# The order of an attention prologue, with filler matmuls in two places

## The chip, the cores and the metric

One Trainium2 chip, all eight of its cores. TensorE (PE) multiplies matrices out of SBUF into PSUM, VectorE (DVE) and ScalarE (ACT) work on either memory, GpSimd (POOL) on SBUF alone, and SyncE (SP) issues the transfers. Each engine runs its own instructions in order and waits on semaphores. The time is that of one execution, in microseconds, of the slowest core; the figure for a kernel is the median of its runs. The profile is of one execution.

## What is computed

Two layers on `x` of 2 x 1024 tokens of 128 numbers. Each layer normalises, attends, adds, normalises, runs a mixture of eight experts (two chosen for each token) and adds. The change lies ahead of the first attention:

```python
x = x + _layernorm(_L0_attn_ref(_layernorm(x), W_qkv, b_qkv, W_out, b_out))
...
qkv = data @ W_qkv + b_qkv                       # 16 heads of 64
scores = einsum('nqhd,nkhd->nhqk', q, k)
attention = softmax(scores / sqrt(64), axis=3)
out = einsum('nhql,nlhd->nqhd', attention, v).reshape(n, l, 1024)
return out @ W_out + b_out
```

## The kernel before, in words

A core takes one batch row of 1024 tokens whole up to the second layer's linear attention, and a quarter of it after. Its tokens are eight tiles of 128, in four groups of two tiles (`XG`, `GROUPS`). The attention runs over eight pairs of heads, each in two halves of 512 queries; for each half the loop goes over eight key tiles: scores, exponential, weighing of the values, and beside it the maxima, keys, queries and values of what comes next. All of that order is written by hand: for every engine one function of the block lists its instructions, and semaphores tie them together.

Products in full float32 precision are made from a rounded leading part and a remainder (`_hi`, `_lo`), three matmuls in a chain. The keys that meet the scores are not the tokens' keys but a chain of differences between token groups, `xd`, so that the two score banks add up from tile to tile. The maxima use the plain leading keys `ka`.

The prologue (lines 499 to 541 on TensorE, 661 to 697 on ScalarE, 893 to 917 on VectorE, 972 to 982 on GpSimd) is what stands ahead of the loop `for n, (first, second, early, late) in enumerate(every)`:

- SyncE loads `x` in four transfers, one for each group, then the first pair's key and query weights (`load_pair`), then the value weights in two halves.
- VectorE: `x_stats(g)` takes statistics of group g (L737, L740); ScalarE's `root(g)` takes the square root (L571); `x_normal(g)` inverts it (L746) and normalises the two tiles (L748) into `xn`, which lies in the tile key_sum. TensorE's `turn_x(g)` transposes them into a half of a score bank (L297), ScalarE's `take_x(g)` copies the leading part (L576), VectorE's `x_rest(g)` makes the remainder (L754).
- GpSimd's `difference(d)` subtracts neighbouring groups (L958); TensorE's `turn_chain(d)` transposes the differences, ScalarE's `take_chain` copies them (L580), VectorE's `chain_rest` makes the remainder (L759). GpSimd also makes the remainders of the weights (`w_lo` L974, `rest_v_weights` L963) and of the first queries and keys (L969).
- TensorE's `project_hi(pv, 0, kc)` makes half kc of the keys for the maxima (L311), ScalarE's `keys_for_maxima` scales and stores them (L592) and raises `ka_ready`. `beside(("q", 0, c))` and `beside(("kd", 0, c))` project queries and chained keys into the bank `misc` (L316 to L318); ScalarE fetches them with `lead_q` (L597), `lead_k` (L605, L608) and `whole` (L615 to L620); the last raises `misc_free`, for which the next user of the bank waits (`take`).
- `find_first_max(i)`, i from 0 to 7, makes scores of one query tile against half of the keys (L338), in the bank `mx` where i is even and in `scores[0]` where it is odd; VectorE's `first_maximum(i)` reduces them (L769) and raises `first_free`, for which number i + 2 waits. `negate(0)` closes them (L780).
- `first_v(kt)`, kt from 0 to 7, projects the values of one key tile into a half of `scores[1]` (L322 to L324). Number kt waits until the copy of number kt - 2 is done. ScalarE copies 0 to 4 (L625), VectorE 5 to 7 (`fetch_v`, L764). ScalarE loads the table of its exponential (L685) ahead of its first copy.

`keep_warm(nc, m, bank, n)` (L77 to L82) issues n bf16 matmuls of 512 columns on the identity into a bank whose content nobody reads. The kernel before has 9 + 2 + 5 of them ahead of the first key projection. On each engine a wait holds everything that stands behind it in the list. In the text, maxima, value groups, copies and token groups are counted from the first: the third maximum is `find_first_max(2)`, the sixth value group `first_v(5)`.

Of the kernel before, what the change touches and what calls it, by code (L numbers as in the profile page):

```python
# [76 lines left out]
def keep_warm(nc, m, bank, matmuls):  # L77


    for _ in range(matmuls):  # L80
        nc.tensor.matmul(bank[:, 0:BANK], m.ident_bf[:, :], m.ident_bf[:, :].unsqueeze(1).broadcast_to([P, TILES, P]),  # L81
                         start=True, stop=True)  # L82
# [55 lines left out]
def attention(nc, m, s):  # L138
# [11 lines left out]
    with ExitStack() as ctx:  # L150
# [134 lines left out]
        def _(pe):  # L285
# [14 lines left out]
            def turn_x(g):  # L300
                pe.wait_ge(s["data_normal"], g + 1)
                turn(turned(g), xn, g).then_inc(s["data_turned"], 1)

            def turn_chain(d):
                pe.wait_ge(s["chain_normal"], 3 - d)
                if d == 2:
                    pe.wait_ge(s["ka_ready"], 2)
                turn(turned_chain(d), xd, d).then_inc(s["chain_turned"], 1)

            def project_hi(out, st, kc):  # L310
                return nc.tensor.matmul(out[:, :], w_hi[:, 1, :], xT_hi[:, C[kc]], start=True, stop=True)  # L311
# [14 lines left out]
            def first_v(kt):  # L326
                if kt == 0:
                    pe.wait_ge(s["wv_split"], 1)
                    pe.wait_ge(s["chain_lo"], 2)
                wait(pe, s["v_copied"], min(kt - 1, SCALAR_V))  # L330
                wait(pe, s["v_fetched"], kt - 1 - SCALAR_V)
                project_v(scores[1][:, kt % 2, :], kt, 0).then_inc(s["v_made"], 1)
# [9 lines left out]
            def find_first_max(i):  # L342
                kc, qt = divmod(i, TILES)
                wait(pe, s["first_free"], i - 1)
                if qt == 0:
                    pe.wait_ge(s["q_lead"], 1)
                    pe.wait_ge(s["ka_ready"], kc + 1)
                if i == 1:
                    pe.wait_ge(s["data_lo"], GROUPS // 2)
                max_pair(first_max(i), 0, qt, kc).then_inc(s["first_full"], 1)  # L350
# [116 lines left out]
            def beside(name):  # L467

                what = name[0]
                if what == "row":  # L470
                    shift_row(name[1])
                elif what == "sum":
                    sum_rows(name[1])
                elif what == "token_sum":
                    sum_tokens(name[1])
                elif what == "proj":
                    project_out(name[1])
                elif what == "bias_row":
                    pe.wait_ge(s["w_out_loaded"], 48)
                    out = take(name)  # L480
                    for st in range(PAIRS):
                        last = nc.tensor.matmul(out[0:1, 0:P], bv_cols[:, st:st + 1], w_out[:, st, :],
                                                start=st == 0, stop=st == LAST)
                    last.then_inc(s["misc_full"], 1)
                elif what == "bias_wide":
                    pe.wait_ge(s["bias_made"], 1)
                    out = take(name)
                    nc.tensor.matmul(out[:, 0:P], m.ones[0:1, :], bias_row[:, :], start=True, stop=True
                                     ).then_inc(s["misc_full"], 1)
                elif what == "v":  # L490
                    if name[1] == 0:
                        pe.wait_ge(s["wv_split"], 2)
                    project_v(take(name), name[1], 1).then_inc(s["misc_full"], 1)
                elif what == "ka":
                    pe.wait_ge(s["w_split"], name[1] + 1)
                    project_hi(take(name), name[1], name[2]).then_inc(s["misc_full"], 1)
                else:
                    project_qk(take(name), what, name[2]).then_inc(s["misc_full"], 1)
# [11 lines left out]
            pe.wait_ge(s["w_split"], 1)  # L510
            pe.wait_ge(s["data_lo"], 2)
            beside(("q", 0, 0))
            turn_x(3)
            find_first_max(0)
            find_first_max(1)
            pe.wait_ge(s["data_hi"], GROUPS)
            pe.wait_ge(s["ka_ready"], 1)
            project_hi(pv, 0, 1).then_inc(s["first_ka"], 1)
            pe.wait_ge(s["data_lo"], GROUPS)
            turn_chain(1)  # L520
            turn_chain(0)
            find_first_max(2)
            beside(("q", 0, 1))
            turn_chain(2)
            find_first_max(3)
            first_v(0)
            find_first_max(4)
            pe.wait_ge(s["chain_lo"], 3)
            beside(("kd", 0, 0))
            first_v(1)  # L530
            find_first_max(5)
            first_v(2)
            beside(("kd", 0, 1))
            find_first_max(6)
            first_v(3)
            first_v(4)
            find_first_max(7)
            for kt in range(SCALAR_V, KEY_TILES):
# [24 lines left out]
        def _(act):  # L563
# [4 lines left out]
            def root(g):  # L568
                act.wait_ge(s["data_var"], g + 1)
                tiles = slice(g * XG, (g + 1) * XG)  # L570
                nc.scalar.activation(rstd[:, tiles], mv[:, tiles, 1], ACT.Sqrt, bias=m.eps[:, 0:1]  # L571
                                     ).then_inc(s["data_root"], 1)

            def take_x(g):
                act.wait_ge(s["data_turned"], g + 1)
                nc.scalar.copy(xT_hi[:, group_cols(g)], turned(g)).then_inc(s["data_hi"], 1)  # L576

            def take_chain(k, d):
                act.wait_ge(s["chain_turned"], k + 1)
                nc.scalar.copy(xT_hi[:, chain_cols(d)], turned_chain(d)).then_inc(s["chain_hi"], 1)  # L580

            def split_weights(st):

                act.wait_ge(s["pair_loaded"], st * 32 + 32)
                nc.scalar.copy(w_hi[:, :, :], w_raw[:, :, :]).then_inc(s["w_hi_ready"], 1)

            def split_v_weights(c):
                act.wait_ge(s["wv_loaded"][c], 16)
                nc.scalar.copy(wv_hi[:, C[c]], wv_raw[:, C[c]]).then_inc(s["wv_hi_ready"], 1)

            def keys_for_maxima(ps, st, kc):
                return nc.scalar.activation(ka[st % 2][:, C[kc]], ps[:, :], ACT.Identity, bias=b_qk[:, st, 1:2])  # L592
# [71 lines left out]
            root(0)  # L664
            root(1)
            take_x(0)
            take_x(1)
            root(2)
            split_weights(0)
            act.wait_ge(s["first_ka"], 1)  # L670
            keys_for_maxima(pv, 0, 0).then_inc(s["ka_ready"], 1)
            root(3)
            take_x(2)
            lead_q(("q", 0, 0))
            take_x(3)
            whole(("q", 0, 0))
            act.wait_ge(s["first_ka"], 2)
            keys_for_maxima(pv, 0, 1).then_inc(s["ka_ready"], 1)
            take_chain(0, 1)
            take_chain(1, 0)  # L680
            split_v_weights(0)
            lead_q(("q", 0, 1))
            whole(("q", 0, 1))
            take_chain(2, 2)
# [38 lines left out]
        def _(dve):  # L723
# [10 lines left out]
            def x_stats(ch, g):  # L734
                dve.wait_ge(s["x_loaded"][g], 16)
                for t in range(g * XG, (g + 1) * XG):
                    last = nc.vector.bn_stats(stats[:, t, :], m.x[:, t, :])  # L737
                ch.link(last)
                for t in range(g * XG, (g + 1) * XG):
                    last = nc.vector.bn_aggr(mv[:, t, :], stats[:, t, :])  # L740
                last.then_inc(s["data_var"], 1)

            def x_normal(ch, g):
                dve.wait_ge(s["data_root"], g + 1)
                tiles = slice(g * XG, (g + 1) * XG)
                ch.link(nc.vector.reciprocal(rstd[:, tiles], rstd[:, tiles]))  # L746
                for t in range(g * XG, (g + 1) * XG):
                    last = nc.vector.tensor_scalar(xn[:, t, :], m.x[:, t, :], mv[:, t, 0:1], rstd[:, t:t + 1],  # L748
                                                   ALU.subtract, ALU.mult)
                last.then_inc(s["data_normal"], 1)  # L750

            def x_rest(g):
                dve.wait_ge(s["data_hi"], g + 1)
                nc.vector.tensor_tensor(xT_lo[:, group_cols(g)], turned(g),  # L754
                                        xT_hi[:, group_cols(g)].bitcast(F32), ALU.subtract).then_inc(s["data_lo"], 1)
# [139 lines left out]
            ch = Chain(dve, s["data_dve"])  # L895
# [3 lines left out]
            x_normal(ch, 1)  # L899
            x_stats(ch, 2)  # L900
            x_rest(0)
            x_normal(ch, 2)
            x_rest(1)
            x_stats(ch, 3)
            x_normal(ch, 3)
            x_rest(2)
            first_maximum(0)
# [1080 lines left out]
```

## Time and profile before

| | us |
|---|---|
| median of 3 runs | 505.69 |
| the runs | 504.81 to 506.46 |
| the profiled execution, its own time | 503.66 |
| its span, on the slowest core (core 5) | 501.9 |
| spans of the eight cores | 496.4 to 501.9 |
| TensorE busy on core 5 | 467.2 (93%) |
| GpSimd, VectorE, ScalarE busy on core 5 | 315.0, 287.9, 263.5 |

The span runs from a core's first instruction to its last; the time of the execution also holds what lies around it. Busy times are sums over the whole span and say little on a prologue of 30 us; that is read from the order of time and from windows. A window's clock is the granted clock of TensorE as a share of full speed: 1.00 is 2.4 GHz, 0.50 is 1.2 GHz. The eight cores run the same instructions on their own data, and their profiles are all in the trace.

### The profile page before, as it was taken

The numbers are of one execution on the slowest core, as the hardware profiler recorded it, in microseconds if no ns is written. First come the engines' busy times: TensorE is split into PE (matmuls) and PEld (weight loads), VectorE is DVE, ScalarE is ACT, GpSimd is POOL, SyncE is SP. The second block draws the span as 40 slices with busy tenths as digits, with TensorE's granted clock in tenths as the row PEclk, the third lists the DMA queues.
The fourth block names the chain that finished last, engine by engine and source line by source line (L and its number), as shares of the span: only waits on it lengthen the run. The fifth ranks groups of instructions, "written<-read, shape, count | busy, mean of one in ns | idle before, by whom it ended". The sixth has DMA issues, their size and how long they took to land. (4 is left out here: it accounts for less than half of the span.)

```text
span 501.9 us, 7264 instructions; the slowest of 8 cores (496.4 to 501.9 us)
## 1 busy us (share of the span) xinstructions
PE 467.2 (93%) x2681; PEld 245.8 (49%) x2681; DVE 287.9 (57%) x525; ACT 263.5 (53%) x401; POOL 315.0 (63%) x181
## 2 busy tenths in 40 slices
PE   7999999999999999999999999999995699958995
PEld 3554445455454554544444544544552454514795
DVE  5665565556456565565755675566248445494533
ACT  4645655655555555464554555545436565352554
POOL 3347786968778988878979779797754923000000
PEclk9599999999999999999999999999996799979998
DMA  4100000201010010123001001000006600000000
GB/s 114 33 12 0 2 23 12 59 1 33 2 42 23 12 30 2 32 49 34 26 8 33 23 0 35 2 21 23 1 1 163 173 0 1 2 0 1 0 2 11
DMA packets 30935, 13.06 MB, mean 26 GB/s; under 512 B 17450, under 2 KB 27828, under 8 KB 30900
## 3 DMA queue, kind: packets, MB, share of 16 engines
q1 hardware_dynamic: 30900, 12.60, 10.7%
q8 instruction: 21, 0.34, 0.3%
q14 instruction: 14, 0.11, 0.1%
HBM read 12.34 MB, written 0.19 MB: 25 GB/s over the span
## 5 line engine op out<-in xcount | busy, mean ns | idle before, releaser
L1006 POOL TENSOR_TENSOR key_sum<-key_sum,probs 128x1024 f32<-128x1024 f32 (+1 forms) x96 | 223.5, 2328 | 45.6 <-ACT probs L636 36.1
L786 DVE TENSOR_REDUCE maxima<-mx 128x2 f32<-128x1024 f32 x120 | 147.0, 1225 | 118.3 <-PE mx L338 118.3
L636 ACT ACTIVATE probs<-scores 128x1024 f32<-128x1024 f32 x128 | 124.4, 1024 | 76.0 <-PE scores L384 63.7
L405 PE MATMUL pv<-probs,v 128*64 128x512 f32 x512 | 123.8, 605 | 0.0
L338 PE MATMUL mx<-ka,q_hi 64*128 64x512 f32 x248 | 63.7, 510 | 1.0 <-DVE maxima L786 1.0
L405 PEld LDWEIGHTS pv<-probs,v 128*64 128x64 f32 x512 | 31.1, 136 | 54.7 <-issue 50.1
L384 PE MATMUL scores<-q_hi,kd_hi 64*128 64x512 f32 x256 | 54.2, 419 | 0.0
L384 PE MATMUL scores<-q_hi,kd_lo 64*128 64x512 f32 x256 | 50.7, 391 | 0.0
L384 PE MATMUL scores<-q_lo,kd_hi 64*128 64x512 f32 x256 | 50.5, 389 | 0.0
L338 PEld LDWEIGHTS mx<-ka,q_hi 64*128 64x128 f32 x248 | 23.5, 186 | 44.5 <-issue 23.0
L1006 POOL TENSOR_TENSOR key_sum<-probs 128x1024 f32<-128x1024 f32 (+1 forms) x16 | 36.8, 2299 | 10.4 <-ACT probs L636 10.4
L81 PE MATMUL C_half<-ident_bf 128*128 128x512 bf16 x63 | 20.3, 469 | 8.1 <-ACT rstd_half L1033 8.0
L642 ACT COPY raw<-pv 128x512 f32<-128x512 f32 x16 | 9.4, 587 | 35.1 <-PE pv L405 35.1
L384 PEld LDWEIGHTS scores<-q_hi,kd_lo 64*128 64x128 f32 x256 | 24.3, 184 | 5.6
L384 PEld LDWEIGHTS scores<-q_lo,kd_hi 64*128 64x128 f32 x256 | 24.2, 185 | 5.2
L384 PEld LDWEIGHTS scores<-q_hi,kd_hi 64*128 64x128 f32 x256 | 24.4, 186 | 3.8 <-ACT probs L636 0.8
L990 POOL TENSOR_TENSOR heads_out<-raw,inv_sum 128x512 f32<-128x512 f32 x14 | 17.9, 1279 | 9.2 <-DMA inv_sum<-inv_sums 9.2
L656 ACT CAST shift<-misc 128x512 bf16<-128x512 f32 x16 | 9.4, 587 | 24.1 <-PE misc L357 24.1
L316 PE MATMUL misc<-xT_hi,w_hi 128*128 128x512 f32 x32 | 16.5, 516 | 0.0
L81 PEld LDWEIGHTS C_half<-ident_bf 128*128 128x128 bf16 x63 | 7.0, 117 | 19.2 <-ACT rstd_half L1033 10.6
L440 PE MATMUL misc<-w_out,heads_out 128*128 128x128 f32 x112 | 16.2, 288 | 0.0
L440 PEld LDWEIGHTS misc<-w_out,heads_out 128*128 128x128 f32 x112 | 13.6, 191 | 4.5 <-issue 4.5
(339 smaller groups left out, 654.4 us busy)
## 6 DMA issues: line engine op xcount, KB each, us to landing
inv_sum<-inv_sums SPq DMA_DIRECT2D x28, 128.0 KB, 2.9
w_raw<-in_L_ffn_W_dram SPq DMA_DIRECT2D x8, 256.0 KB, 6.1
w<-in_L_ffn_W_dram SPq DMA_DIRECT2D x8, 256.0 KB, 7.0
w_raw<-in_L_attn_W_qkv_dram SPq DMA_DIRECT2D x8, 128.0 KB, 2.1
sum_cols<-row_sum SPq DMA_DIRECT2D x56, 1.0 KB, 1.7
x<-in_L_attn_data_dram SPq DMA_DIRECT2D x4, 128.0 KB, 2.9
probs<-in_L_attn_W_qkv_dram SPq DMA_DIRECT2D x2, 256.0 KB, 5.2
w_out<-in_L_attn_W_out_dram SPq DMA_DIRECT2D x1, 512.0 KB
```

Of the source, the lines that this page charges most:

```text
L81: nc.tensor.matmul(bank[:, 0:BANK], m.ident_bf[:, :], m.ident_bf[:, :].unsqueeze(1).broadcast_to([P, TILES, P]), start=True, stop=True)
L316: nc.tensor.matmul(out[:, :], w_hi[:, j, :], xT_hi[:, cols], start=True, stop=False)
L338: last = nc.tensor.matmul(out[:, h, :], q_hi[st % 2][HALF[h], tok], ka[st % 2][HALF[h], C[kc]], start=True, stop=True)
L384: last = nc.tensor.matmul(out[:, h, :], keys[b][HALF[h], tok], queries[b][HALF[h], C[c]], start=restart and part == 0, stop=not restart an ...
L405: last = nc.tensor.matmul(pv[HALF[h], :], v[:, kt, cols], probs[:, u % RING, h, :], start=kt == 0, stop=kt == KEY_TILES - 1)
L440: last = nc.tensor.matmul(out[:, tok], heads_out[:, tok], w_out[:, half // 2, :], start=True, stop=True)
L636: nc.scalar.activation(probs[:, u % RING, :, :], scores[u % 2][:, :, :], ACT.Exp, scale=HD ** -0.5).then_inc(s["exp_done"], 1)
L642: nc.scalar.copy(raw[:, :], pv[:, :]).then_inc(s["raw_ready"], 1)
L656: nc.scalar.copy(shift[:, :], got(name)[:, :]).then_inc(s["misc_free"], 1)
L786: nc.vector.tensor_reduce(maxima[:, i // 2, :, i % 2], mx[:, :, :], X, ALU.max).then_inc(s["mx_free"], 1)
L990: nc.gpsimd.tensor_tensor(heads_out[:, :], raw[:, :], inv_sum[:, :], ALU.mult).then_inc(s["normalised"], 1)
L1006: nc.gpsimd.tensor_tensor(key_sum[half % 2][:, heads, :], old, probs[:, u % RING, heads, :], ALU.add).then_inc(s["keys_added"], 1)
```

## The change

On TensorE, three fillers stand behind the first query projection and three behind the second half of the keys; the third maximum moves ahead of the key differences' turns, and each later value group moves one place earlier against the maxima, with the second key projection behind the seventh maximum. On ScalarE two roots and the first half of the value weights move earlier. On VectorE the statistics of the last group move ahead of the second remainder, and the third normalising behind it.

```diff
@@ TensorE @@
             beside(("q", 0, 0))
+            pe.wait_ge(s["ka_ready"], 1)
+            keep_warm(nc, m, pv, 3)
             turn_x(3)
             find_first_max(0)
             find_first_max(1)
             pe.wait_ge(s["data_hi"], GROUPS)
-            pe.wait_ge(s["ka_ready"], 1)
             project_hi(pv, 0, 1).then_inc(s["first_ka"], 1)
+            keep_warm(nc, m, take(("q", 0, 1)), 3)
+            find_first_max(2)
             pe.wait_ge(s["data_lo"], GROUPS)
             turn_chain(1)
             turn_chain(0)
-            find_first_max(2)
             beside(("q", 0, 1))
+            find_first_max(3)
             turn_chain(2)
-            find_first_max(3)
             first_v(0)
+            first_v(1)
             find_first_max(4)
             pe.wait_ge(s["chain_lo"], 3)
             beside(("kd", 0, 0))
-            first_v(1)
+            first_v(2)
             find_first_max(5)
-            first_v(2)
+            first_v(3)
+            find_first_max(6)
             beside(("kd", 0, 1))
-            find_first_max(6)
-            first_v(3)
             first_v(4)
             find_first_max(7)
@@ ScalarE @@
             take_x(0)
+            root(2)
             take_x(1)
-            root(2)
             split_weights(0)
+            root(3)
             act.wait_ge(s["first_ka"], 1)
             keys_for_maxima(pv, 0, 0).then_inc(s["ka_ready"], 1)
-            root(3)
             take_x(2)
...
             keys_for_maxima(pv, 0, 1).then_inc(s["ka_ready"], 1)
+            split_v_weights(0)
             take_chain(0, 1)
             take_chain(1, 0)
-            split_v_weights(0)
             lead_q(("q", 0, 1))
@@ VectorE @@
             x_stats(ch, 2)
             x_rest(0)
+            x_stats(ch, 3)
+            x_rest(1)
             x_normal(ch, 2)
-            x_rest(1)
-            x_stats(ch, 3)
             x_normal(ch, 3)
             x_rest(2)
             first_maximum(0)
```

## Rows read from the trace of the kernel before

**Rows 1.** The cores' spans and mean granted TensorE clock; cores 2, 3, 5, 7.

```profile
core 2: 497.0 us, clock 0.972
core 3: 499.2 us, clock 0.960
...
core 5: 501.9 us, clock 0.963
...
core 7: 499.5 us, clock 0.961
```

**Rows 2.** Order of time, ScalarE (start, length, work): first loop exponentials; cores 2, 3, 5, 7.

```profile
28.45 1.95 ACT L636 ACTIVATE probs<-scores 128x1024 f32<-128x1024 f32 x2 [0.77 <-PE scores L390]
...
28.47 1.95 ACT L636 ACTIVATE probs<-scores 128x1024 f32<-128x1024 f32 x2 [0.77 <-PE scores L390]
...
33.28 1.03 ACT L636 ACTIVATE probs<-scores 128x1024 f32<-128x1024 f32 x1 [0.77 <-PE scores L390]
...
29.23 1.95 ACT L636 ACTIVATE probs<-scores 128x1024 f32<-128x1024 f32 x2 [0.78 <-PE scores L390]
```

**Rows 3.** Windows (busy PE, PEld, DVE, ACT, POOL; clock; DMA), 14 to 16: cores 2, 5.

```profile
14.00:16.00 2.00, 1.79 (x9) 0.95 (x7) 2.00 (x4) 1.61 (x4) 1.13 (x1) 1.00 0.53 78
...
14.00:16.00 2.00, 1.87 (x7) 1.11 (x7) 1.95 (x4) 1.10 (x3) 0.39 (x1) 0.50 0.53 80
```

**Rows 4.** Order of time, TensorE of core 5, 7 to 18 us; in brackets, idle before.

```profile
7.30 1.24 PE L81 MATMUL pv<-ident_bf 128*128 128x512 bf16 x5
...
11.61 0.44 PE L297 MATMUL scores<-ident,key_sum 128*128 128x128 f32 x2 [0.82 <-DVE key_sum L748]
...
14.13 1.11 PE L297 MATMUL scores<-ident,key_sum 128*128 128x128 f32 x4 [0.99 <-DVE xT_lo L754]
```

**Rows 5.** Order of time on core 2: TensorE (four), ScalarE (five), VectorE (one).

```profile
10.63 0.44 PE L297 MATMUL scores<-ident,key_sum 128*128 128x128 f32 x2 [0.52 <-DVE key_sum L748]
...
13.15 0.66 PE L297 MATMUL scores<-ident,key_sum 128*128 128x128 f32 x4 [0.98 <-DVE xT_lo L754]
...
16.19 0.50 PE L322 MATMUL scores<-wv_hi,xT_hi 128*128 128x512 f32 x1 [0.40 <-POOL wv_lo L963]
...
19.10 0.50 PE L338 MATMUL scores<-ka,q_hi 64*128 64x512 f32 x2
...
11.38 0.69 ACT L615 ACTIVATE probs<-misc,b_qk 128x512 f32<-128x512 f32 x1
...
14.16 0.63 ACT L589 CAST wv_hi<-probs 128x512 fp32r<-128x512 f32 x1
...
16.72 1.28 ACT L685 ACT_TABLE_LOAD   x1
...
18.12 0.57 ACT L625 COPY v<-scores 128x512 f32<-128x512 f32 x1
...
19.83 1.31 ACT L625 COPY v<-scores 128x512 f32<-128x512 f32 x2
...
25.05 1.28 DVE L764 COPY v<-scores 128x512 f32<-128x512 f32 x2
```

**Rows 6.** Tile x on core 5: issues of its transfers, and time to landing.

```profile
L261 SPq DMA_DIRECT2D x<-in_L_attn_data_dram x4: 387/420/429, 0.7 to 2.1; - x4
...
DMA to landing us min/median/max: 2.3/2.9/3.7
```

**Rows 7.** Order of time, VectorE and GpSimd: core 5 (two rows), core 2 (two).

```profile
8.30 1.08 DVE L748 TENSOR_SCALAR key_sum<-x,row_sum 128x128 f32<-128x128 f32 x2
...
8.57 0.73 POOL L974 TENSOR_TENSOR w_lo<-w_raw,w_hi 128x256 fp32r<-128x256 f32 x1 [1.31 <-ACT w_hi L585]
...
7.40 0.60 DVE L748 TENSOR_SCALAR key_sum<-x,row_sum 128x128 f32<-128x128 f32 x2
...
8.37 0.73 POOL L974 TENSOR_TENSOR w_lo<-w_raw,w_hi 128x256 fp32r<-128x256 f32 x1 [1.57 <-ACT w_hi L585]
```

**Rows 8.** Windows of core 3, 375 to 390 us.

```profile
375.00:390.00 15.00, 9.48 (x24) 3.54 (x24) 13.80 (x51) 7.59 (x21) 10.60 (x18) 0.50 0.82 233
```

## The prediction

> **What bounds the kernel now.** First the view of the cores: the time is that of the slowest one, core 5 with 501.9 us [rows 1]. A core's time splits at its first exponential, where the attention loop begins. That start is 28.45 us on core 2, 28.47 on core 3, 29.23 on core 7 and 33.28 on core 5 [rows 2]; what is left of each span is 468.5, 470.7, 470.3 and 468.6. So the rest does not shrink where the start is late: the loop gives nothing back, and a prologue that is 1 us shorter on a core ends that core 1 us earlier. Core 5 is the slowest because of its prologue, though the longest rest is on core 3.
>
> Why core 5 starts late is seen in the windows of all cores and in TensorE's order of time. In 14 to 16 us core 5 has half the clock (0.50, the 1.2 GHz level) and core 2 has 1.00 [rows 3]. Four of the eight cores stand there as core 2 does, four below 1.00 as core 5. Ahead of the fall TensorE of core 5 stood still for 0.82 us, until the last row group was normalised, and for 0.99 us, until the fourth remainder, which VectorE makes only behind the first maximum [rows 4]. Core 7 lost no clock there; it starts 4.05 us before core 5, and I take that as the price of one low stretch.
>
> **The change, part by part.** All of it is in the prologue; the loop and what follows are untouched.
>
> Fillers in the first pause: three bf16 matmuls of 512 columns. Five of them take 1.24 us [rows 4], the last one overlapping what follows by some 0.2, so 0.21 each and 0.63 together. TensorE of core 5 is idle from 10.79 (11.61 less 0.82, [rows 4]) and can issue from about 10.65, so they end at 11.28. The key scaling for which they wait follows at once on the first key projection on ScalarE and is over by then; behind that wait only the turn and the first maxima are queued. They cost nothing where the last row group is normalised later than their end, at most 0.63 elsewhere.
>
> The last group's statistics ahead of the second remainder, and the roots ahead of the copy and of the key scaling: the four input transfers are issued by 2.1 us and land within 3.7 [rows 6], by 5.8; VectorE reaches these statistics at about 7.3 and does not wait. The last normalising then waits for no root. On core 5 it ends between 10.2 and 10.8 (the later where GpSimd's key difference holds it) instead of just ahead of 11.61, so the turn starts behind the fillers at 11.28: 0.3 gained there, and the same on core 7, whose prologue is like it up to the fall. On core 2 the turn was at 10.63 behind a pause of 0.52 [rows 5], the fillers end there too: nothing gained.
>
> The price of that move: on core 2 the third normalising goes from 7.40 [rows 7] to about 8.05, behind the statistics and the remainder. On core 5 its two tiles take 1.08 us instead of 0.60, because the second starts inside GpSimd's weight remainder of 0.73 us that begins at 8.57; on core 2 this begins at 8.37, so the moved tiles now meet it [rows 7]. A tile that starts before it is free, one that starts inside is held: 0 to 0.48 us on cores like 2 and 3. I take 0.2, as the computed start of the second tile (8.3) lies beside the edge. The Trainium skill, "SBUF — State Buffer", section Who interferes with whom, says that a VectorE instruction in a two-port mode and a GpSimd instruction exclude one another, and the later one blocks. By that rule, with GpSimd first, the hold would be whole and the sum below 501.7 instead of 501.4; core 5's row agrees with it.
>
> Fillers and the third maximum in the second pause: these fillers wait for `misc_free`, which ScalarE gives at 12.07 on core 2 (11.38 plus 0.69, [rows 5]), and end at 12.8. The third maximum needs the first one's bank, free at 12.8, and issues for 0.44 until 13.27. The turns of the key differences started at 13.15 behind a 0.98 pause [rows 5] and now start 0.1 later; the query projection behind them starts 0.3 earlier, as the maximum no longer lies between. The pause is gone.
>
> The value weights ahead of the chain's copies: their cast of 0.63 goes from 14.16 [rows 5] to 12.8, into ScalarE's idle time; its transfer was there without a wait. The chain's copies, queued behind it, are reached at 13.4, before they are due. GpSimd's remainder moves up by 1.4 us, so the first value group, which waited for it until 16.19 [rows 5], starts at 15.4 behind the chain's last turn: 0.8 earlier.
>
> Values one place earlier: this 0.8 does not reach the end. The second value group, now ahead of the fifth maximum, runs freely; the third waits for ScalarE's first value copy, which stands behind the table load of 1.28 at 16.72 and came at 18.12 [rows 5]. The load moves up by 0.3 with the query projection, so the copy starts at 17.83 and the third group at 18.46. The sixth maximum, at 19.10 before [rows 5], is then at 19.26. The fourth group waits for the second copy (19.83 before [rows 5], now 19.74) until 20.38, and the sixth for the fourth copy until 24.36, since the last key projection now stands behind the seventh maximum. TensorE stops for about 0.5 us there, twice. VectorE's fetch of the sixth group, at 25.05 before [rows 5], is late by up to 0.35 and the rest of the queue with it. Bounds for this reorder on a core at full clock: 0.6 gained, if the copies come faster than I place them, and 0.6 lost; I take 0.2 lost.
>
> **The sum.** Cores like 2 and 3: 28.47 + 0.2 + 0.2 = 28.9. Cores like 5 and 7: 29.23 - 0.3 + 0.2 = 29.1, if the clock holds. The slowest is core 3 with 28.9 + 470.7 = 499.6 (core 7: 29.1 + 470.3 = 499.4). Around the span lie 503.66 - 501.9 = 1.8 us, so 501.4, which is 2.3 under the profiled execution. The median of the runs is 2.0 above that execution: 33.28 + 470.7 + 1.8 = 505.8 is what comes out when a late core also has the long rest, so the median already holds that draw, and without late cores no such sum exists. I keep 501.4, 4.3 under the median.
>
> **The rivals.**
> *The clock still falls on some core.* For it: the change leaves a pause of 0.4 behind the first key projection and opens the two of 0.5. Against it: core 2 had pauses of 0.52 and 0.98 within 3 us [rows 5] and kept 1.00. A low stretch costs up to 4.05; on the core with the longest rest that is 29.1 + 2 to 4 + 470.7 + 1.8 = 503.6 to 505.6. Chance 0.12. The Trainium skill, "TensorE: Matmul & The Clock Gate", section A second HAM failure mode, tells of a kernel whose frequent short stops between groups of matmuls let the clock swing; no row here shows it for stops as short as these.
> *The fillers are not what decides.* Cores 2 and 5 had pauses nearly alike ([rows 4, 5]) and only one fell, so something beside the pauses has a part, and fillers of this size may not reach it. Then late cores stay with 0.3 less, and the median is 505.4. Against it: the fall comes right behind the two pauses. Chance 0.07.
> *Slower.* The new stops let the clock fall later and on every core, and the low stretch reaches into the loop, where TensorE is busy throughout. A stretch like the tail's on core 3, whose 15 us from 375 to 390 are all at 0.50 [rows 8], would cost half of that, 7.5 us: 28.9 + 7.5 + 470.7 + 1.8 = 508.9. It decides from a loss of 5.8 on the core with the longest rest. Against it: the two stops are 4 us apart, less idle time than core 2 bore at full clock. Chance 0.03.
>
> **How the numbers follow.** The forecast has 0.78, the rivals 0.12, 0.07 and 0.03. Low end 500.0: the reorder gains 0.6 instead of losing 0.2, no hold, and a longest rest of 470.3. High end 504.2: with the hold and the reorder's loss whole 502.1, and above that the lower third of the first rival. About 0.3% (1.5 us) is what a measurement of this kernel can tell from no change, so faster means under 504.2. Faster: the forecast and a third of the first rival, 0.82; slower 0.03; same the rest, 0.15.
>
> **What would show it.** Right: granted clock 1.00 from 10 to 30 us on all eight cores, starts between 28.3 and 29.5, rests of 467 to 471, and TensorE waiting for ScalarE's copies ahead of the third, fourth and sixth value group. A 0.50 in any core's 10 to 30 us shows the first or the second rival, one that reaches beyond 30 us the slow one. Wrong in size: starts under 28 or over 30 at full clock, or a median above 504.2.

## The result and the profile after

The changed kernel takes 502.69 us, the median of 20 runs, against 505.46 for the kernel before beside it: the ratio is 0.9948, 95% interval 0.9931 to 0.9965. That is faster by 2.8 us, more than the bound of 0.3%, and 1.3 us above the forecast of 501.4. The profiled execution took 502.84. The ratios, here and below, leave out the few executions in which half of the cores ran at a lower clock, and are not the quotients of the medians beside them.

The cores' spans and clocks of the changed kernel, against [rows 1]; core 2 is now the slowest, core 4 the fastest:

```profile
core 2: 500.9 us, clock 0.972
...
core 4: 497.0 us, clock 0.973
core 5: 499.3 us, clock 0.973
```

Its first loop exponentials on ScalarE, in order of time (start, length, work), on cores 2, 4 and 5, against [rows 2]:

```profile
28.84 1.95 ACT L638 ACTIVATE probs<-scores 128x1024 f32<-128x1024 f32 x2 [0.78 <-PE scores L390]
...
28.65 1.95 ACT L638 ACTIVATE probs<-scores 128x1024 f32<-128x1024 f32 x2 [0.78 <-PE scores L390]
...
29.11 1.95 ACT L638 ACTIVATE probs<-scores 128x1024 f32<-128x1024 f32 x2 [0.78 <-PE scores L390]
```

Core 5 starts 4.17 us before its start in [rows 2]. All eight starts lie between 28.65 (core 4) and 29.23 (core 0); before, core 5's was 33.28. The late cores are gone, and so is what made them late: the window of 10 to 30 us of the changed kernel (busy PE, PEld, DVE, ACT, POOL; clock; DMA), here cores 2 and 5, which answer to [rows 3]:

```profile
10.00:30.00 20.00, 18.74 (x93) 10.38 (x92) 15.45 (x22) 14.20 (x29) 8.59 (x8) 1.00 0.19 41
...
10.00:30.00 20.00, 18.73 (x92) 10.53 (x91) 15.73 (x21) 14.06 (x28) 8.85 (x8) 1.00 0.19 38
```

The granted clock is 1.00 here, and in the same window of the six other cores. TensorE of core 2 in order of time (in brackets the idle time ahead, and its releaser), against [rows 5]; line numbers behind line 512 are two higher than before:

```profile
9.39 0.44 PE L297 MATMUL scores<-ident,key_sum 128*128 128x128 f32 x2 [0.65 <-DVE key_sum L750]
...
10.37 0.82 PE L81 MATMUL pv<-ident_bf 128*128 128x512 bf16 x3
11.03 0.38 PE L297 MATMUL scores<-ident,key_sum 128*128 128x128 f32 x2
...
12.46 0.82 PE L81 MATMUL misc<-ident_bf 128*128 128x512 bf16 x3
13.21 0.50 PE L338 MATMUL mx<-ka,q_hi 64*128 64x512 f32 x2
13.64 0.66 PE L297 MATMUL scores<-ident,key_sum 128*128 128x128 f32 x4
...
15.56 0.48 PE L322 MATMUL scores<-wv_hi,xT_hi 128*128 128x512 f32 x1
...
20.48 0.50 PE L322 MATMUL scores<-wv_hi,xT_hi 128*128 128x512 f32 x1 [0.46 <-ACT v L627]
...
24.42 0.50 PE L322 MATMUL scores<-wv_hi,xT_hi 128*128 128x512 f32 x1 [0.53 <-ACT v L627]
```

The pauses of 0.52 and 0.98 [rows 5] have fillers in them and no idle time in brackets. From 9 to 25 us three stops are left: 0.65 at the third token group's turn, 0.46 and 0.53 at the fourth and the sixth value group. The last two wait for value copies of ScalarE; a table load stands ahead of the first copy, and what each stop comes from is tried below:

```profile
16.59 1.28 ACT L687 ACT_TABLE_LOAD   x1
...
18.00 0.57 ACT L627 COPY v<-scores 128x512 f32<-128x512 f32 x1
...
23.76 1.09 ACT L627 COPY v<-scores 128x512 f32<-128x512 f32 x2
```

**Where the missing 1.3 us are.** The slowest core is core 2: 28.84 of start, 500.9 - 28.84 = 472.1 of rest, 502.84 - 500.9 = 1.9 around the span. The start is as forecast, the rest is 1.4 above the 470.7 that the sum took. Core 4 has a rest of 497.0 - 28.65 = 468.4, core 5 one of 499.3 - 29.11 = 470.2. Two windows in which these three differ, from 352 to 362 us and from 450 to 458 us, in the order of cores 2, 4 and 5:

```profile
352.00:362.00 10.00, 9.35 (x54) 5.27 (x52) 2.73 (x5) 3.03 (x4) 6.14 (x4) 0.83 0.01 2
...
450.00:458.00 8.00, 6.69 (x33) 4.71 (x31) 2.15 (x13) 3.14 (x8) 0.00 (x0) 0.79 0.00 0
...
352.00:362.00 10.00, 9.38 (x72) 5.98 (x72) 4.22 (x9) 4.46 (x5) 6.76 (x6) 1.00 0.01 2
...
450.00:458.00 8.00, 7.11 (x44) 4.44 (x44) 1.54 (x5) 1.27 (x4) 0.00 (x0) 1.00 0.00 0
...
352.00:362.00 10.00, 9.40 (x56) 5.05 (x52) 3.05 (x5) 3.12 (x4) 5.94 (x4) 0.83 0.01 2
...
450.00:458.00 8.00, 6.69 (x41) 4.11 (x39) 2.57 (x15) 3.15 (x8) 0.00 (x0) 1.00 0.00 0
```

Core 2 is low in both, core 5 in the first, core 4 in neither, and their rests stand 1.8 to 1.9 apart. ScalarE's table loads behind each of the two windows, first on core 2, then on core 4, show where the time went:

```profile
374.92 1.28 ACT L722 ACT_TABLE_LOAD   x1
465.62 1.28 ACT L1696 ACT_TABLE_LOAD   x1
...
372.60 1.28 ACT L722 ACT_TABLE_LOAD   x1
461.71 1.28 ACT L1696 ACT_TABLE_LOAD   x1
```

Core 2 is 2.32 late against core 4 at the first and 3.91 at the second; ahead of the windows it was 0.70 late (348.05 against 347.35 on L658) and 2.28 (437.48 against 435.20 on L1035). So each of the two stretches cost it 1.6 us. Core 5 lost 1.5 in the first and nothing in the second. They lie beyond anything the change touches; no run was made to move them.

The slowest core gained far more than the average one: over the executions that the ratios use, the slowest core's span fell by 2.7 us (503.28 in the kernel before, beside the first four experiments, to 500.58) and a core's mean span by 0.8 (499.64 to 498.83).

### The profile page after: what moved, and what is told of

The parts are those of the page before. It is cut to its first block and busy times, and to the rows that moved or that the text cites. A ratio compares the mean times of both kernels' runs of the same rounds, so it can differ in the third digit from the quotient of the medians.

```text
span 500.9 us, 7275 instructions; the slowest of 8 cores (497.0 to 500.9 us)
## 1 busy us (share of the span) xinstructions
PE 465.3 (93%) x2687; PEld 245.1 (49%) x2687; DVE 289.1 (58%) x525; ACT 263.1 (53%) x401; POOL 314.9 (63%) x181
## 5 line engine op out<-in xcount | busy, mean ns | idle before, releaser
L81 PE MATMUL C_half<-ident_bf 128*128 128x512 bf16 x63 | 19.0, 441 | 9.4 <-ACT rstd_half L1035 9.2
L384 PEld LDWEIGHTS scores<-q_hi,kd_hi 64*128 64x128 f32 x256 | 24.4, 187 | 3.9 <-issue 1.7
L992 POOL TENSOR_TENSOR heads_out<-raw,inv_sum 128x512 f32<-128x512 f32 x14 | 17.9, 1280 | 6.4 <-DMA inv_sum<-inv_sums 6.3
L658 ACT CAST shift<-misc 128x512 bf16<-128x512 f32 x16 | 9.4, 586 | 23.5 <-PE misc L357 23.5
```

The costliest lines, as they stand in the source:

```text
L384: last = nc.tensor.matmul(out[:, h, :], keys[b][HALF[h], tok], queries[b][HALF[h], C[c]], start=restart and part == 0, stop=not restart an ...
L992: nc.gpsimd.tensor_tensor(heads_out[:, :], raw[:, :], inv_sum[:, :], ALU.mult).then_inc(s["normalised"], 1)
```

## The experiments

The theory was that a clock that falls behind TensorE's two pauses makes the late cores; the rivals were that the moves do the work, not the fillers, and that the reorder costs something of its own. The fillers alone, the kernel without them, the normalising order of before and the later table load stood beside a kernel before of 505.15, the other four beside one of 505.64. A core "fell" where its granted clock went to 0.50 between 10 and 30 us; such counts are of the one execution that was profiled.

**The fillers alone.** The kernel before with both sets of fillers and their waits, nothing moved:

```diff
             beside(("q", 0, 0))
+            pe.wait_ge(s["ka_ready"], 1)
+            keep_warm(nc, m, pv, 3)
             turn_x(3)
...
-            pe.wait_ge(s["ka_ready"], 1)
             project_hi(pv, 0, 1).then_inc(s["first_ka"], 1)
+            keep_warm(nc, m, take(("q", 0, 1)), 3)
```

> The kernel before with the six fillers alone, none of the moves. Theory (the fillers hold TensorE's clock and the moves give little): granted clock 1.00 from 10 to 30 us on all eight cores, starts of the loop between 28.4 and 29.6 us, time 502.3 to 503.3, the same as the changed kernel within 0.3%. Rival (the gain is from the moves, which shorten the pauses): some cores still fall to 0.50 as in the kernel before and start at 30.7 to 33.3, time 504.5 to 506.

Measured: 502.96, ratio 0.9957 (0.9941 to 0.9974). The clock is 1.00 from 10 to 30 us on all eight cores, the starts 28.37 to 29.54. TensorE of core 5 in this kernel, where before it stood still for 0.82 and 0.99 [rows 4]:

```profile
11.71 0.44 PE L297 MATMUL scores<-ident,key_sum 128*128 128x128 f32 x2 [0.15 <-DVE key_sum L750]
...
14.23 0.66 PE L297 MATMUL scores<-ident,key_sum 128*128 128x128 f32 x4 [0.21 <-DVE xT_lo L756]
```

Nothing comes earlier here: the turns start 0.10 later than in [rows 4], and yet core 5 reaches its loop at 29.54 instead of 33.28. Work that computes nothing gave 3.7 us back to that core. The clock is what was lost. The theory held in clock, starts and time.

**Without the fillers.** The changed kernel less its two `keep_warm` lines:

```diff
             pe.wait_ge(s["ka_ready"], 1)
-            keep_warm(nc, m, pv, 3)
             turn_x(3)
...
-            keep_warm(nc, m, take(("q", 0, 1)), 3)
             find_first_max(2)
```

> The changed kernel without its six fillers, all moves kept. Theory (the fillers hold the clock): the pauses are about 0.2 to 0.5 ahead of the last group's turn and 0.6 behind the second half of the keys, so some cores, fewer than the four of eight before, fall to 0.50 and start at 30.5 to 33; time 503.5 to 505. Rival (the moves alone shorten the pauses enough): all cores at 1.00 and starts of 28.3 to 29.2, time 502.3 to 502.9.

Measured: 502.03, ratio 0.9945 (0.9925 to 0.9964), not to be told from the changed kernel, and below the range of theory and rival alike. One core of eight fell, core 3, and started at 30.33; the others stayed at 1.00 and started at 28.70 to 29.12. Core 3 in this kernel, TensorE's pause ahead of the third maximum, and its windows from 14 to 17 and 17 to 20 us (line numbers as in the kernel before):

```profile
13.21 0.50 PE L338 MATMUL mx<-ka,q_hi 64*128 64x512 f32 x2 [0.66 <-DVE maxima L769]
```

```profile
14.00:17.00 3.00, 3.00 (x12) 1.81 (x10) 2.60 (x4) 1.74 (x4) 1.15 (x1) 0.50 0.08 1
17.00:20.00 3.00, 3.00 (x14) 2.00 (x13) 2.25 (x3) 2.61 (x5) 1.29 (x1) 0.97 0.00 0
```

The moves alone take away nearly all falls, the fillers alone take away all; together they are worth no more than either. Behind the pauses that the moves leave (0.64 at the third group's turn, 0.27 and 0.66 here) one core fell, at 13.8 us, but the fall was over by 17.2 and cost 1.2 to 1.6, not 4.

**The normalising order of before.** The changed kernel with VectorE's statistics and ScalarE's roots put back (the roots' lines as they were, not shown):

```diff
             x_rest(0)
-            x_stats(ch, 3)
-            x_rest(1)
             x_normal(ch, 2)
+            x_rest(1)
+            x_stats(ch, 3)
             x_normal(ch, 3)
```

> The changed kernel with the order of statistics, normalising and roots of before, on VectorE and ScalarE. Theory (on cores that normalised group 3 ahead of GpSimd's weight remainder the move costs up to 0.5 us, on the others it gains 0.3): the third group's two tiles take 0.60 where they end ahead of the remainder and about 1.1 where they meet it; starts 28.3 on the first kind of core and 29.3 on the second, all at clock 1.00; time within 0.5 us of the changed kernel. Rival (the move is needed, since the fillers alone do not cover the longer first pause): a clock of 0.50 on some core and 504 or more.

Measured: 503.04, ratio 0.9951 (0.9932 to 0.9970); 1.00 in the prologue on all cores. The starts fall into two kinds. The third normalising on VectorE and GpSimd's weight remainder beside it, cores 2 and 1, which start at 28.47 and 29.53:

```profile
7.78 0.60 DVE L750 TENSOR_SCALAR key_sum<-x,row_sum 128x128 f32<-128x128 f32 x2
...
8.44 1.01 DVE L750 TENSOR_SCALAR key_sum<-x,row_sum 128x128 f32<-128x128 f32 x2
...
8.58 0.80 POOL L976 TENSOR_TENSOR w_lo<-w_raw,w_hi 128x256 fp32r<-128x256 f32 x1 [1.75 <-ACT w_hi L587]
```

On the five cores where it takes 0.60 the starts are 28.47 to 28.73, on the three where it is held (1.01 to 1.13) 29.35 to 29.53. Cores 3 and 4 are the closest pair: the third normalising begins at 8.01 and 8.16, takes 0.60 and 1.09, and the loop starts at 28.71 and 29.35. So the two kinds of prologue in [rows 2], 28.5 and 29.2, are for the most part this hold. The theory held (the starts are up to 0.4 above it), and the move neither gains nor loses on the median; it evens the starts out at 28.65 to 29.23.

**The third maximum alone.** The kernel before with one line moved:

```diff
             project_hi(pv, 0, 1).then_inc(s["first_ka"], 1)
+            find_first_max(2)
             pe.wait_ge(s["data_lo"], GROUPS)
             turn_chain(1)
             turn_chain(0)
-            find_first_max(2)
```

> The kernel before with one move: the third maximum ahead of the turns of the key differences; no filler, nothing else. It splits the second pause: 0.65 us stay ahead of that maximum. Theory (the two pauses together make the clock fall, and either remedy is enough for most cores): at most two of eight cores fall to 0.50, the others start at 28.3 to 29.3; time 502.5 to 504.5. Rival (the first pause decides): as many cores fall as in the kernel before, three or more, time 504.5 to 505.7.

Measured: 502.76, ratio 0.9944 (0.9920 to 0.9968). Five cores fell (0, 2, 3, 5 and 6), where at most two were expected: that part failed, though the time is in the theory's range. Each fall was short. Core 3 of this kernel, windows from 14, 17 and 20 us on:

```profile
14.00:17.00 3.00, 2.78 (x10) 2.06 (x11) 2.77 (x6) 1.56 (x4) 0.97 (x2) 0.58 0.48 84
17.00:20.00 3.00, 3.00 (x12) 1.57 (x11) 2.12 (x3) 2.81 (x5) 2.40 (x2) 0.85 0.00 0
20.00:24.00 4.00, 4.00 (x17) 2.41 (x17) 2.97 (x4) 3.80 (x10) 1.29 (x1) 1.00 0.00 0
```

The five start at 29.99 to 30.42 (mean 30.17), the others at 28.55 to 29.14. All five had their third normalising held (1.01 to 1.13), as had core 1, which did not fall and starts at 29.14; against it such a fall costs 1.0 in the mean. So in this execution no core fell for long, though more cores fell than in the kernel before; that this is why the time came down is likely, not shown.

**The normalising alone.** The kernel before with the earlier statistics and, on ScalarE, the earlier roots:

```diff
             x_rest(0)
-            x_normal(ch, 2)
-            x_rest(1)
             x_stats(ch, 3)
+            x_rest(1)
+            x_normal(ch, 2)
             x_normal(ch, 3)
...
+            root(2)
             take_x(1)
-            root(2)
             split_weights(0)
+            root(3)
             act.wait_ge(s["first_ka"], 1)
             keys_for_maxima(pv, 0, 0).then_inc(s["ka_ready"], 1)
-            root(3)
```

> The kernel before with only the earlier statistics and roots (VectorE and ScalarE), no filler, third maximum at its old place. It shortens the first pause and leaves the second at 0.98. Theory (the two pauses together): at most two of eight cores fall, starts 28.6 to 29.3 on the others, time 502.5 to 504.5. Rival (the second pause decides alone): three or more cores fall, 504.5 to 505.7.

Measured: 504.28, ratio 0.9969 (0.9951 to 0.9987), the smallest gain of all. The first pause is gone on all cores (0.32 to 0.34 ahead of the first maximum are left, and 0.38 to 0.66 at the third group's turn), the second stays at 0.98 to 1.00, and three cores fell (0, 1 and 5). The count is the rival's, the time lies in the theory's range. Cores 1 and 2 of this kernel, TensorE behind the second pause, and their windows from 17 to 20 us:

```profile
13.70 0.68 PE L297 MATMUL scores<-ident,key_sum 128*128 128x128 f32 x4 [0.98 <-DVE xT_lo L754]
...
13.48 0.66 PE L297 MATMUL scores<-ident,key_sum 128*128 128x128 f32 x4 [1.00 <-DVE xT_lo L754]
```

```profile
17.00:20.00 3.00, 3.00 (x8) 1.40 (x7) 1.55 (x2) 2.97 (x6) 1.28 (x1) 0.50 0.00 0
...
17.00:20.00 3.00, 3.00 (x14) 1.62 (x13) 2.72 (x4) 2.97 (x8) 1.13 (x1) 1.00 0.00 0
```

Core 1 is still at 0.50 from 20 to 24 us and starts at 32.89, core 2 starts at 28.77, behind the same pause. With the first pause gone cores still fall, and one of them for long; which of the cores falls is not decided by the second pause's length.

**The table load later.** The changed kernel with ScalarE's table load behind the third value copy and the second copy ahead of the first keys':

```diff
-            nc.scalar.activation(inv_tok[:, 0, 1:2], m.eps[:, 0:1], ACT.Exp)
             first_v(0)
+            first_v(1)
             lead_k(("kd", 0, 0))
             whole(("kd", 0, 0))
-            first_v(1)
             first_v(2)
+            nc.scalar.activation(inv_tok[:, 0, 1:2], m.eps[:, 0:1], ACT.Exp)
             lead_k(("kd", 0, 1))
```

> The changed kernel with ScalarE's exponential table loaded behind its third value copy instead of ahead of the first, and its second copy ahead of the first keys' copy. Theory (on a core at full clock the end of the prologue is set by TensorE waiting for ScalarE's value copies): TensorE's 0.47 us stop ahead of the fourth value group is gone, the sixth group starts 0.9 earlier, the loop starts 0.7 to 1.0 earlier on every core (27.7 to 28.3), time 501.6 to 502.1. Rival (VectorE's maxima set it): starts change by less than 0.2, time as the changed kernel's.

Measured: 501.29, ratio 0.9936 (0.9913 to 0.9959), starts 27.78 to 28.42. On core 2 the stop of 0.46 is gone, that of 0.53 ahead of the sixth value group stays, 0.87 earlier. So the first stop came from what had stood ahead of the second value copy, the table load and the first keys' copies; the second stop did not. The starts are nearly as the theory had them, the time is 0.3 below its range:

```profile
23.55 0.50 PE L322 MATMUL scores<-wv_hi,xT_hi 128*128 128x512 f32 x1 [0.53 <-ACT v L627]
```

**Both stops.** The same, with the load behind the fourth copy, that copy ahead of the second keys' one, and TensorE's eighth maximum ahead of the fifth value group (against the changed kernel; the load's old place and the second copy as in the last diff, not shown):

```diff
             beside(("kd", 0, 1))
-            first_v(4)
             find_first_max(7)
+            first_v(4)
...
             first_v(2)
+            first_v(3)
+            nc.scalar.activation(inv_tok[:, 0, 1:2], m.eps[:, 0:1], ACT.Exp)
             lead_k(("kd", 0, 1))
             whole(("kd", 0, 1))
-            first_v(3)
             first_v(4)
```

> The changed kernel with ScalarE's table load behind its fourth value copy, the second copy ahead of the first keys' copy, the fourth ahead of the second keys' copy, and TensorE's eighth maximum ahead of the fifth value group. Theory (ScalarE's copies and then VectorE's last maximum set the end of the prologue): both 0.5 us stops of TensorE are shorter, starts 27.3 to 27.8, which is 0.4 below the version with the table load moved alone; time 500.8 to 501.8, if the rests are as there. Rival (the later second keys' copy delays the sixth and seventh value group by as much): starts 27.8 to 28.4.

Measured: 501.37, ratio 0.9918 (0.9895 to 0.9941), starts 27.14 to 28.26. On core 2 one stop of 0.28 is left, and the loop starts at 27.17:

```profile
23.88 0.50 PE L322 MATMUL scores<-wv_hi,xT_hi 128*128 128x512 f32 x1 [0.28 <-ACT v L627]
```

The mean start of the eight cores is 28.91 in the changed kernel, 28.11 with the later table load and 27.52 here: 1.4 in all, more than the 0.46 and 0.53 for which TensorE stood still. The maxima move up too; that they make the difference was not tried. The theory held in its time and nearly in its starts. This version beats the kernel before and the changed one in its median; against the table load alone the median cannot tell it apart.

**The changed kernel once more**, beside the last four:

> The changed kernel itself, for a second trace and for a comparison on the same chip. Theory: clock 1.00 from 10 to 30 us on all eight cores, starts 28.6 to 29.3, and a slowest core whose rest is 471 to 472.5, as the rest is drawn anew on each core by where the low stretches of the tail fall; time 502.2 to 503.2. Rival (the rest of 472.1 on one core was a single odd draw): longest rest 470.7 or less, 501.4.

Measured: 502.89, ratio 0.9949 (0.9927 to 0.9972), all cores at 1.00 in the prologue, starts 28.52 to 29.34. Its profiled execution took 501.45, with a longest rest of 470.2, where the theory had 471 to 472.5: in that the rival was right, in the median the theory. So the very execution that the forecast describes does occur, and the median lies 1.4 above it.

**More executions than the profiled ones.** Each core's mean granted clock is on record for every execution. Its mean over all cores, and over the executions that the ratios use, is 0.9666 in the kernel before, 0.9680 with the normalising alone, 0.9692 with the third maximum alone, and 0.9698 to 0.9703 in the six other versions, in which no core or one fell. The profiled executions rank the kernels in the same way.

## Why the prediction was right

**What bounds the kernel** was right: late prologues, because the clock falls around TensorE's pauses. Fillers with no other effect brought the gain, which is the plainest proof. That the loop gives nothing back shows too: core 5 started 4.83 behind core 2 [rows 2], and in the kernel before it still is 4.87 behind, 320 us on (ScalarE, cores 5 and 2):

```profile
352.15 0.59 ACT L656 CAST shift<-misc 128x512 bf16<-128x512 f32 x1 [1.39 <-PE misc L357]
...
347.28 0.58 ACT L656 CAST shift<-misc 128x512 bf16<-128x512 f32 x1 [1.38 <-PE misc L357]
```

It does not take both pauses. In the kernel before core 1 fell at 12.0 us, behind the first one and ahead of the second (TensorE, then windows):

```profile
11.34 0.44 PE L297 MATMUL scores<-ident,key_sum 128*128 128x128 f32 x2 [0.83 <-DVE key_sum L748]
13.91 1.11 PE L297 MATMUL scores<-ident,key_sum 128*128 128x128 f32 x4 [0.50 <-DVE xT_lo L754]
```

```profile
11.40:12.00 0.60, 0.60 (x4) 0.43 (x6) 0.21 (x1) 0.19 (x1) 0.60 (x1) 1.00 0.19 34
12.20:12.40 0.20, 0.20 (x4) 0.00 (x0) 0.10 (x1) 0.20 (x1) 0.00 (x0) 0.50 0.99 302
```

Nor were the pauses of cores 2 and 5 as alike as the prediction says: 0.82 against 0.52 for the first, and core 5 has one of 0.40 more, ahead of the third group's turn. The price of 4.05 for one low stretch fits the long falls; short ones cost 0.9 to 1.5.

**The fillers** take 0.66 a set (10.37 to 11.03 on core 2), forecast 0.63. The prediction never said which of fillers and moves is needed. Either is enough. Its rival that the fillers do not decide was right only in that the moves do it as well; the clock held, and its 505.4 did not come.

**The normalising.** On core 5 the turn came at 11.30, forecast 11.28. On core 2 it came at 11.03, forecast 10.63: the third normalising began at 8.61, not at 8.05, and the third group's turn now waits 0.65 for it. The later begin is not the move's doing. VectorE's second statistics on core 2, in the changed kernel and in the kernel before:

```profile
4.36 0.49 DVE L739 BATCH_NORM_STATS2 row_sum<-x 128x6 f32<-128x128 f32 x2 [0.51 <-DMA x<-in_L_attn_data_dram]
...
3.78 0.45 DVE L737 BATCH_NORM_STATS2 row_sum<-x 128x6 f32<-128x128 f32 x2
```

In this execution they wait 0.51 for the transfer of `x` and begin 0.58 later. On cores 1, 3 and 4 of the changed kernel they begin at 3.63 to 3.92, and the third normalising at 8.13 to 8.17, close to the forecast; the turn there comes at 10.84 to 10.98, still 0.2 to 0.35 behind the forecast, as the third group's turn waits on cores 1 and 3 too (0.39 and 0.40). So "cores like 2 and 3" are no kinds of core: which core is late at this place changes from execution to execution, with the landing of `x` among other things. The hold was mis-placed too. VectorE and GpSimd of core 2 in the changed kernel, then core 1:

```profile
8.61 0.72 DVE L750 TENSOR_SCALAR key_sum<-x,row_sum 128x128 f32<-128x128 f32 x2
...
9.44 1.04 DVE L750 TENSOR_SCALAR key_sum<-x,row_sum 128x128 f32<-128x128 f32 x2
...
9.41 0.74 POOL L960 TENSOR_TENSOR key_sum<-key_sum 128x256 f32<-128x256 f32 x1 [0.42 <-DVE key_sum L750]
...
8.17 1.12 DVE L750 TENSOR_SCALAR key_sum<-x,row_sum 128x128 f32<-128x128 f32 x2
...
8.48 0.73 POOL L976 TENSOR_TENSOR w_lo<-w_raw,w_hi 128x256 fp32r<-128x256 f32 x1 [1.50 <-ACT w_hi L587]
```

The third is held by 0.12 on core 2 and by 0.52 on core 1; the fourth now meets the key difference and takes 1.04 instead of 0.60 [rows 7], which on core 2 the fillers cover: they end at 11.03, it at 10.48. The Trainium skill, "SBUF — State Buffer", section Who interferes with whom, has VectorE and GpSimd lock one another out of the ports they share; these rows agree with it in kind: the wait is up to 0.52 where a GpSimd instruction of 0.73 had begun.

**The reorder.** The 0.4 that core 2 was behind at 11.03 was 0.16 at the first value group (15.56, forecast 15.4) and 0.1 at the two stops: the groups behind them start at 20.48 and 24.42, forecast 20.38 and 24.36, after 0.46 and 0.53, forecast 0.5 twice. The third value group, forecast to wait for the first copy, starts at 18.61 (forecast 18.46) with no idle time in brackets. ScalarE's copies set the pace from 18 us on, as forecast, so most of what TensorE lost ahead of them did not reach the end. VectorE's fetch of the sixth group came at 25.42, 0.37 later than in [rows 5] (forecast up to 0.35), and the loop at 28.84, forecast 28.9, by a path that is 0.4 later in its middle. That the terms of 0.2 for the hold and 0.2 for the reorder add up on core 2 is in part luck, since its late `x` was in neither. The reorder by itself is better read from the normalising order of before: its five cores without a hold start at 28.66 in the mean, those of the kernel before that neither fell nor were held at 28.49, so it lost 0.2, as taken.

**The sum.** Starts 28.84 and 28.68 on cores 2 and 3 (forecast 28.9), 29.11 and 28.98 on cores 5 and 7 (29.1), 1.9 around the span (1.8). The terms of the start and around the span came out; 501.4 was 1.3 too low. The mis-sized term is the longest rest: 470.7 forecast, 472.1 measured. The step behind it was "the median already holds that draw, and without late cores no such sum exists". One execution's longest rest was taken for the longest there is; in the ten profiled executions of this study it goes from 469.7 to 474.3, and is over 472 in four of them. Late starts hid this, as the slowest core then was the late one, not the one with the longest rest.

**The rivals.** The clock did not fall in the changed kernel, and the stops of 0.46 and 0.53 did not make it fall; the slow rival's stretch into the loop did not come. The Trainium skill, "TensorE: Matmul & The Clock Gate", section A second HAM failure mode, tells of short stops that let the clock swing: the falls around pauses of 0.65 to 0.99 here agree with it, stops of half a microsecond 4 us apart show nothing of it. The pause of 0.4 behind the first key projection, which the prediction counted for this rival, is 0.39 to 0.66 on seven cores of the changed kernel, and the clock held behind it too.

**Open.** What decides whether a core falls behind a given pause, and whether a fall is over by 18 us or lasts beyond 22. Cores with like pauses did all three. One thing goes with it: in the kernel before and in the one with the third maximum alone, eight of the ten cores whose third normalising was held fell, and one of the six others. A held core has a stop of 0.39 to 0.46 more at the third group's turn and one of 0.81 to 0.83, not 0.52 to 0.59, ahead of the last group's. No run changed the hold alone.

## What to carry to other kernels

Split a core's time at the first instruction of the long loop, and look at the granted clock ahead of it on every core: a pause of under a microsecond was worth 4 us where the clock fell behind it. Fillers that compute nothing, or all of the useful work moved into the pauses, serve alike, and one of them is enough; a single move left falls. When the slowest core is mended the next one sets the time, so take the longest remainder from several executions, and look for a stall such as a table load ahead of a copy that frees a bank.

## What the runs showed of the hardware

A fall has two prices here. On nine cores of four kernels the clock was back at 1.00 between 16.8 and 17.9 us; they started at 29.96 to 30.71, which is 0.9 to 1.5 late against comparable cores of the same kernel that did not fall. On four cores of two kernels it was back only between 22.3 and 24.4 us; the start was 32.32 to 33.28, or 3.1 to 4.1 late. No fall ended in between. And a fall comes around pauses that look harmless, on some cores only, with the same instructions on all eight: behind a last pause of 0.65 to 0.67 us in two kernels, around one of 0.98 or 0.99 in two others, and once behind one of 0.83. Shorter or like stops, 0.27 to 0.83, lay ahead of each.
